# One order of work for blocks 1 to 7 of the first feed-forward of a macaron layer

### Which function is being tuned?

```python
x = x + 0.5 * ffn(layernorm(x), W_r, W_k, W_v, mu_r, mu_k)
x = x + attention(layernorm(x), w_q, w_k, w_v, w_o)
x = x + 0.5 * ffn(layernorm(x), W_r, W_k, W_v, mu_r, mu_k)

def ffn(x, W_r, W_k, W_v, mu_r, mu_k):
    x_prev = concatenate([zeros, x[:, :-1, :]], axis=1)
    xr = mu_r * x + (1.0 - mu_r) * x_prev
    xk = mu_k * x + (1.0 - mu_k) * x_prev
    r = sigmoid(einsum('btc,dc->btd', xr, W_r))
    k = einsum('btc,dc->btd', xk, W_k)
    return r * einsum('btc,dc->btd', square(relu(k)), W_v)
```

### What does the change do?

Blocks 1 to 7 get one order on every engine. VectorE: the last two gates of the block before, the statistics of four tokens' tiles, then of four keys' tiles, the first gate, the difference, the second gate, both mixes, the edge. ScalarE: the eight relus, four token norms, two gates, four key norms, two gates. SyncE: four turns, then four keys, each with a load of x behind it. GpSimd: adds as the gates come, with the roots between them. The loads of the fold weights (`av`, `ao`) are issued in two halves, and block 4 uses the buffers of r that blocks 0 to 3 use.

```diff
@@ -259,7 +259,7 @@
         return xn2_last[t - NT + 4] if t >= NT - 4 else xn2[t % 2]
 
     def r_buf(n, m):
-        return r_first[m - 2] if n < 4 and m >= 2 else ff(n)["r"][m % 2]
+        return r_first[m - 2] if n < 5 and m >= 2 else ff(n)["r"][m % 2]
 
     pr = [nc.alloc_psum_tensor(f"ps{k}", [128, 1024], F32) for k in range(4)]
 
@@ -357,8 +357,8 @@
         e.wait_ge(nrm_done[1], t + 1)
         if t // 4 == 4:
             for m in (2, 3):
-                wait_emptied(e, ("v", 3, m))
-            e.wait_ge(add_done, 16)
+                wait_emptied(e, ("v", 4, m))
+            e.wait_ge(add_done, 20)
         elif t // 4 == 6:
             for k in (22, 23):
                 e.wait_ge(x1_st[k % XS], 16 * (k // XS + 1))
@@ -382,24 +382,13 @@
         for t in range(8, XS):
             sp_x(e, t)
         for n in range(1, NB):
-            if n == 1:
-                for t in range(8, 12):
-                    sp_turn(e, t)
-                for t in range(2):
-                    sp_keys(e, t)
-                    sp_x(e, XS + t)
-            for m in (2, 3):
+            for m in range(4):
+                sp_turn(e, 4 * n + 4 + m)
+            for m in range(4):
                 sp_keys(e, 4 * n - 4 + m)
-            for m in (2, 3):
                 sp_x(e, 4 * n + 8 + m)
-            sp_turn(e, 4 * n + 8)
-            sp_turn(e, 4 * n + 9)
-            for m in range(2):
-                sp_keys(e, 4 * n + m)
-                sp_x(e, 4 * n + 12 + m)
-                sp_turn(e, 4 * n + 10 + m)
-        sp_keys(e, NT - 2)
-        sp_keys(e, NT - 1)
+        for t in range(NT - 4, NT):
+            sp_keys(e, t)
 
     def sp_probs(e, i):
         wid = chunks(i)
@@ -488,8 +477,8 @@
     def pool_weights(e, nm, dst, k, h):
         e.dma_start(out=dst[:, 1024 * k:1024 * k + 1024], in_=wd[nm][:, 1024 * k:1024 * k + 1024]).then_inc(h, 16)
 
-    def pool_fold(e, nm, dst, h):
-        for j in range(4):
+    def pool_fold(e, nm, dst, h, lo=0, hi=4):
+        for j in range(lo, hi):
             e.dma_start(out=dst[:, 2048 * j:2048 * j + 2048], in_=wd[nm][:, 2048 * j:2048 * j + 2048]).then_inc(h, 16)
 
     def pool_rstd(e, k, o):
@@ -519,16 +508,22 @@
         else:
             e.dma_start(out=rows(out_hbm, 4 * BLK[n] + m), in_=x[:]).then_inc(out_st[m], 16)
 
-    def pool_fold_loads(e):
-
-        n = NB - 1
-        for t in (20, 21, 24, 25):
+    def pool_fold_first(e):
+
+        for t in (20, 21):
+            e.wait_ge(x1_st[t % XS], 16 * (t // XS + 1))
+        e.wait_ge(nrm_done[1], 22)
+        pool_fold(e, "av", gv, g_ld["v"], 0, 2)
+        e.wait_ge(xnf_ld, 64 * (NB - 2))
+        pool_fold(e, "ao", go, g_ld["o"], 0, 2)
+
+    def pool_fold_rest(e):
+        wait_full(e, ("k", NB - 1, 7))
+        pool_fold(e, "ao", go, g_ld["o"], 2, 4)
+        for t in (24, 25):
             e.wait_ge(x1_st[t % XS], 16 * (t // XS + 1))
         e.wait_ge(nrm_done[1], 26)
-        pool_fold(e, "av", gv, g_ld["v"])
-        wait_full(e, ("k", n, 7))
-        e.wait_ge(xnf_ld, 64 * (n - 1))
-        pool_fold(e, "ao", go, g_ld["o"])
+        pool_fold(e, "av", gv, g_ld["v"], 2, 4)
 
     def pool_ffn1(e):
         e.memset(half[:], -0.5).then_inc(half_set, 1)
@@ -559,38 +554,32 @@
         pool_rstd1(e, 11)
         pool_add(e, 0, 2)
         pool_add(e, 0, 3)
-        pool_rstd(e, 1, 0)
-        pool_rstd(e, 1, 1)
-        pool_add(e, 1, 0)
-        pool_rstd(e, 1, 2)
-        pool_add(e, 1, 1)
-        pool_rstd(e, 1, 3)
-        pool_rstd1(e, 12)
-        pool_rstd1(e, 13)
-        pool_add(e, 1, 2)
-        pool_rstd(e, 1, 4)
-        pool_rstd(e, 1, 5)
-        pool_add(e, 1, 3)
-        pool_rstd1(e, 14)
-        pool_rstd1(e, 15)
+        for t in range(4):
+            pool_rstd(e, 1, t)
         for n in range(2, NB):
-            if n > 2:
-                pool_add(e, n - 1, 3)
-            pool_rstd(e, 1, 4 * n - 2)
-            pool_rstd(e, 1, 4 * n - 1)
-            pool_rstd1(e, 4 * n + 8)
-            pool_rstd1(e, 4 * n + 9)
             if n == NB - 1:
-                pool_fold_loads(e)
-            pool_add(e, n, 0)
-            pool_add(e, n, 1)
+                pool_fold_first(e)
+            if n < 6:
+                pool_add(e, n - 1, 0)
+                pool_add(e, n - 1, 1)
             for m in range(2):
-                pool_rstd(e, 1, 4 * n + m)
-                pool_rstd1(e, 4 * n + 10 + m)
-            pool_add(e, n, 2)
+                if n >= 6:
+                    pool_add(e, n - 1, 2 + m)
+                pool_rstd1(e, 4 * n + 4 + 2 * m)
+                pool_rstd1(e, 4 * n + 5 + 2 * m)
+                if n < 6:
+                    pool_add(e, n - 1, 2 + m)
+            for m in range(4):
+                pool_rstd(e, 1, 4 * n - 4 + m)
+            if n == NB - 1:
+                pool_fold_rest(e)
+            if n >= 5:
+                pool_add(e, n, 0)
+                pool_add(e, n, 1)
+        pool_add(e, NB - 1, 2)
         pool_add(e, NB - 1, 3)
-        pool_rstd(e, 1, NT - 2)
-        pool_rstd(e, 1, NT - 1)
+        for t in range(NT - 4, NT):
+            pool_rstd(e, 1, t)
         wait_full(e, ("v", NB - 1, 3))
         pool_fold(e, "ak", gk, g_ld["k"])
         wait_full(e, ("M", 15))
@@ -983,47 +972,28 @@
         dve_edge(e, 1)
         for t in range(8, 12):
             dve_stats1(e, t)
-        dve_stats2(e, 0)
-        dve_stats2(e, 1)
-        dve_gate(e, 1, 0)
-        dve_diff_all(e, 2)
-        dve_gate(e, 1, 1)
-        dve_xk(e, 2, 0, 8)
-        dve_xr(e, 2, 0, 8)
-        dve_edge(e, 2)
-        for m in (2, 3):
-            dve_gate(e, 1, m)
-            dve_stats2(e, m)
+        for t in range(4):
+            dve_stats2(e, t)
         for n in range(1, NB):
             if n > 1:
-                if n > 2:
-                    dve_gate(e, n - 1, 3)
-                dve_stats2(e, 4 * n - 2)
-                dve_stats2(e, 4 * n - 1)
-                dve_stats1(e, 4 * n + 8)
-                dve_stats1(e, 4 * n + 9)
-                if n + 1 < NB:
-                    dve_diff_all(e, n + 1)
-                    dve_xk(e, n + 1, 0, 8)
-                    dve_xr(e, n + 1, 0, 5)
-                dve_gate(e, n, 0)
-                if n + 1 < NB:
-                    dve_xr(e, n + 1, 5, 8)
-                dve_gate(e, n, 1)
-                if n + 1 < NB:
-                    dve_edge(e, n + 1)
-                for m in range(2):
-                    dve_stats2(e, 4 * n + m)
-                    dve_stats1(e, 4 * n + 10 + m)
-                dve_gate(e, n, 2)
-            else:
-                dve_stats1(e, 12)
-                dve_stats1(e, 13)
-                dve_stats2(e, 4)
-                dve_stats2(e, 5)
-                dve_stats1(e, 14)
-                dve_stats1(e, 15)
+                dve_gate(e, n - 1, 2)
+                dve_gate(e, n - 1, 3)
+                for m in range(4):
+                    dve_stats1(e, 4 * n + 4 + m)
+                for m in range(4):
+                    dve_stats2(e, 4 * n - 4 + m)
+            dve_gate(e, n, 0)
+            if n + 1 < NB:
+                dve_diff_all(e, n + 1)
+            dve_gate(e, n, 1)
+            if n + 1 < NB:
+                dve_xk(e, n + 1, 0, 8)
+                dve_xr(e, n + 1, 0, 8)
+                dve_edge(e, n + 1)
+        dve_gate(e, NB - 1, 2)
         dve_gate(e, NB - 1, 3)
+        dve_stats2(e, NT - 4)
+        dve_stats2(e, NT - 3)
         dve_fold(e, "M", M, 1, 4)
         dve_stats2(e, NT - 2)
         dve_stats2(e, NT - 1)
@@ -1163,7 +1133,7 @@
         o = 4 * n + m
         p, h = wait_filled(e, ("r", n, m))
         if o >= 4:
-            e.wait_ge(add_done, o - 1 if o >= 18 else o - 3)
+            e.wait_ge(add_done, o - 1 if o >= 22 else o - 3)
         e.activation(r_buf(n, m)[:], p, AF.Sigmoid).then_inc(h, 1)
 
     def act_ffn1(e):
@@ -1188,45 +1158,22 @@
             act_gate(e, 0, m)
         for t in (6, 7):
             act_norm1(e, t)
-        for oc in range(8):
-            act_relu(e, 1, oc)
-        for t in range(8, 12):
-            act_norm1(e, t)
-        for m in range(4):
-            act_gate(e, 1, m)
-            if m % 2 == 1:
-                act_norm2(e, m - 1)
-                act_norm2(e, m)
-        for oc in range(8):
-            act_relu(e, 2, oc)
-        act_norm1(e, 12)
-        act_norm1(e, 13)
-        act_gate(e, 2, 0)
-        act_norm2(e, 4)
-        act_norm2(e, 5)
-        act_norm1(e, 14)
-        act_gate(e, 2, 1)
-        act_norm1(e, 15)
-        for n in range(2, NB):
-            if n > 2:
-                for oc in range(8):
-                    act_relu(e, n, oc)
-            act_norm2(e, 4 * n - 2)
-            act_norm2(e, 4 * n - 1)
-            if n > 2:
-                act_gate(e, n, 0)
-                act_gate(e, n, 1)
-            act_norm1(e, 4 * n + 8)
-            act_norm1(e, 4 * n + 9)
+        for n in range(1, NB):
+            for oc in range(8):
+                act_relu(e, n, oc)
```

(14 more changed lines are left out.)

### Where does the old version spend its time?

The page is one execution under the profiler, slowest core; times in us unless marked ns, Lnnn a source line. Parts: engine busy times, 40 slices in busy tenths (PEclk is TensorE's granted clock), DMA queues, the critical chain, the costliest instruction groups (busy, mean ns, idle before and its releaser), DMA issues.

```text
span 1450.3 us, 20759 instructions; the slowest of 8 cores (1445.9 to 1450.3 us)
## 1 busy us (share of the span) xinstructions
PE 1415.9 (98%) x6772; PEld 654.9 (45%) x6772; DVE 685.9 (47%) x1287; ACT 523.1 (36%) x852; POOL 369.1 (25%) x450
## 2 busy tenths in 40 slices
PE   7999599999999999999999999999999999999998
PEld 5444244444444444444444444444444444444443
DVE  6676888862300013433433435353566655544442
ACT  2455355455222323232232333233334433333322
POOL 4154455444400000000111111111233333223331
PEclk9999799999999999999999999999999999999999
DMA  8856565536860000443433434553588474355521
GB/s 164 188 145 142 144 167 153 159 88 133 161 106 0 0 1 15 96 109 82 116 90 93 101 92 103 127 139 95 134 197 231 151 191 103 119 143 146 146 102 73
DMA packets 205513, 172.13 MB, mean 119 GB/s; under 512 B 170448, under 2 KB 170448, under 8 KB 205408
## 3 DMA queue, kind: packets, MB, share of 16 engines
q1 hardware_dynamic: 179632, 92.05, 27.3%
q0 software_dynamic: 25312, 78.66, 20.3%
q10 hardware_dynamic: 464, 0.11, 0.0%
HBM read 92.38 MB, written 58.75 MB: 104 GB/s over the span
## 4 chain that ended last, share of the span: by engine, by line
PE 88%; DVE 4%; DMA 3%; issue 2%; POOL 1%; SPq 1%; ACT 1%; DVEq 0%; ACTq 0%; POOLq 0%
PE ps L821 15%; PE ps L840 15%; PE ps L661 13%; PE ps L648 13%; PE ps L654 13%; PE ps L810 8%; PE ps L798 8%; PE ps L785 4%; DMA wr<-wr 2%; DVE xk L911 1%; DVE bn L883 1%; SPq L353 1%; DMA xs<-x 1%; DVE xr L911 1%; DVE xr L902 0%
## 5 line engine op out<-in xcount | busy, mean ns | idle before, releaser
L661 PE MATMUL ps<-wv,relu 128*128 128x512 bf16 x1008 | 225.2, 382 | 17.0 <-DVE r L967 16.3
L840 PE MATMUL ps<-V,pT 128*128 128x512 bf16 x1056 | 233.1, 379 | 0.0
L821 PE MATMUL ps<-K,Q 128*128 128x512 bf16 (+3 forms) x1152 | 233.1, 361 | 0.0
L654 PE MATMUL ps<-wr,xr 128*128 128x512 bf16 x1024 | 226.2, 379 | 1.8 <-DMA wr<-wr 1.8
L648 PE MATMUL ps<-xk,wk 128*128 128x512 bf16 x1024 | 224.9, 380 | 1.4 <-ACT relu L1158 1.1
L1248 ACT ACTIVATE pc<-ps,nmax 128x512 bf16<-128x512 f32 (+1 forms) x144 | 93.7, 651 | 273.4 <-DVE nmax L1048 187.7
L821 PEld LDWEIGHTS ps<-K,Q 128*128 128x128 bf16 x1152 | 110.6, 98 | 122.1
L661 PEld LDWEIGHTS ps<-wv,relu 128*128 128x128 bf16 x1008 | 98.8, 98 | 138.1 <-issue 21.7
L840 PEld LDWEIGHTS ps<-V,pT 128*128 128x128 bf16 x1056 | 102.3, 98 | 120.8 <-issue 0.3
L648 PEld LDWEIGHTS ps<-xk,wk 128*128 128x128 bf16 x1024 | 100.2, 98 | 122.9 <-issue 3.2
L654 PEld LDWEIGHTS ps<-wr,xr 128*128 128x128 bf16 x1024 | 100.2, 98 | 122.8 <-issue 2.3
(11 more groups left out here) (66 smaller groups left out, 1109.9 us busy)
## 6 DMA issues: line engine op xcount, KB each, us to landing
x<-S_x SPq DMA_DIRECT2D x64, 512.0 KB, 3.9
xs<-x SPq DMA_DIRECT2D x32, 512.0 KB, 5.0
S_x<-xs POOLq DMA_DIRECT2D x32, 512.0 KB, 3.4
S_x<-x POOLq DMA_DIRECT2D x32, 512.0 KB, 4.3
out<-x POOLq DMA_DIRECT2D x30, 512.0 KB, 4.5
S_n<-xn POOLq DMA_DIRECT2D x32, 256.0 KB, 5.8
wk<-wk POOLq DMA_DIRECT2D x16, 256.0 KB, 6.5
wr<-wr POOLq DMA_DIRECT2D x16, 256.0 KB, 9.1
```

The lines of the kernel that those rows point to most:

```text
L654: t = e.matmul(bank(b + h), c3(F["xr"][n % 2])[:, c, 128 * m:128 * m + 128], c3(F["wr"], 1024)[:, c, 512 * h:512 * h + 512], start=(c == 0 ...
L661: t = e.matmul(bank(b + h), c3(F["relu"])[:, c, 128 * m:128 * m + 128], c3(F["wv"], 1024)[:, c, 512 * h:512 * h + 512], start=(c == 0), st ...
L821: t = e.matmul(bank(p)[:, 0:w], q3[:, k, 128 * (i % 4):128 * (i % 4) + 128], K[:, c, k, 0:w], start=(k == 0), stop=(k == 7 and c < len(wid ...
L840: t = e.matmul(bank(p + h), c3(pT[g % RING], 128)[:, j, :], V[:, 4 * c + j, 512 * h:512 * h + 512], start=(a == 0 and j == 0), stop=(a == ...
```

### What were the times without the change?

| | us |
|---|---|
| measured, median of 3 runs | 1547.5 (1457.37 to 1579.98) |
| the profiled execution's own time | 1451.89 |
| its span on the slowest core | 1450.3 |
| PE busy in the span | 1415.9 (98%) |
| DVE busy | 685.9 (47%) |
| ACT busy | 523.1 (36%) |
| POOL busy | 369.1 (25%) |

### What was expected?

TensorE was taken to set the end in blocks 1 to 7; block 2 would end at 151.2 us instead of 171.06, so 19.8 us go and the profiled 1451.9 becomes about 1432. Predicted 1434 us, range 1425 to 1455.

### Faster or slower?

New time over old: 0.9846, so faster.

| | before | after |
|---|---|---|
| median of 4 runs, us | 1502.43 (1456.95 to 1579.98) | 1447.91 (1434.18 to 1678.78) |
| the two fastest runs, us | 1456.95, 1457.37 | 1434.18, 1437.39 |
| ratio | 1 | 0.9846, 95% interval 0.9804 to 0.9887 |

A forecast was written before the change was run, and what follows sets the result against it.

The forecast's parts named there:

- The sum: Block 2 ends at 109.83 + 41.4 = 151.2 us instead of 171.06, so 19.8 us go.
- The reference: Whole kernel: the profiled 1451.9 us becomes about 1432, repeated runs spread a little higher; 1434 us predicted.
- The cause of the gap: Block 2: TensorE waited 16.30 us for VectorE's gate (2,0), late by statistics ahead of it waiting 7.59 us for x.
- The slack of the next xk: End of a block: the next xk is ready some 6 us before TensorE wants it.
- the last tile read in block 2: The x tiles of block 2 land some 4 us before VectorE wants them.
- blocks 3 to 7 kept 41.4 us each: VectorE has some 36 us of work in 41.4 a block, so the order should hold in blocks 3 to 7.
- The rival: xk 6 us late in six blocks, fold waiting 8 us: 44 us lost against 20, 1476 us; slower by over 2%: 0.05.

### Why was the prediction right about the stretch and wrong in its reference?

**The main cause.** Before, TensorE had one long gap in blocks 1 to 7: in block 2 it waited 16.3 us for VectorE's gate (2,0), and its clock fell in that gap. The change closed it: six blocks from block 2 to the fold took 248.6 us instead of 268.4, and the time fell by 1.5% (ratio 0.9846, 0.9804 to 0.9887). What closed it is the lists of several engines put in step, not one move. With VectorE's gates of block 2 alone moved early, the six blocks took 270.3 us, for the wait turned up at the next k product (8.6 us for xk, 5.6 us for a sigmoid). With VectorE's statistics of block 1 alone moved early they took 263.1, and with both moves 264.9 (waits of 4.3 us for xk and 6.8 us for the same sigmoid). Undone one at a time in the changed kernel, the gates' place cost 8 us (256.8), and SyncE's list, with keys and loads again between the token turns, cost 35 (283.9), more than the whole gain, as those keys' norms now stand behind ScalarE's gates. The lists of ScalarE and GpSimd were not undone alone, so their shares are not shown.

**The sum: right.** The prediction took what block 2 lasted beyond the 41.4 us of each later block, 19.8 us, as what would go, with no wait put in its place. On core 7 the six blocks gave 268.43 - 248.63 = 19.8. The ratio gave 1.54% of 1457 us, 22.4 us, with an interval of 16.5 to 28.6. The 2.6 us beyond 19.8 lie within that interval, and the traces have no place for them: block 2 began at 107.8 us before and after (median of the cores, after without 4 and 5), and from the fold to the end the cores took 1072.0 to 1072.9 us before and no less after.

**The reference: wrong.** The figure of 1434 us was worked out from the profiled execution, "the profiled 1451.9 becomes about 1432; repeated runs spread a little higher". That step failed: repeated runs did not spread a little. After, two took 1434.18 and 1437.39 us, close to the figure, and two 1458.43 and 1678.78; before, they went from 1456.95 to 1579.98, with medians of 1547.5 (three runs) and 1502.43 (four). Beside those medians, 1434 reads as a gain of 7.3% or 4.6%, three to five times the measured 1.5%. The sum itself forecast 19.8 of 1451.9, 1.4%, which is also what the chance of 0.81 for a change within 2% says, and that ratio should have been the forecast, said of whichever time before it is held against. That the median after, 1447.91, lies between 1425 and 1455 is luck: it is the mean of 1437.39 and 1458.43.

**The cause of the gap: too simple.** The prediction blamed the statistics ahead of gate (2,0) and an x tile that landed 7.6 us late, behind relus held up by other statistics, done after block 2's mixes. With these last ones alone moved early, the statistics ahead of the gate still waited 8.1 us for loads of x (10.3 before), gate (2,0) came only 5.6 us earlier (44.9 instead of 50.5 us after the block's start) and 5.3 of 19.8 us were gained. The difference and thirteen mixes stood ahead of that gate as well; the prediction put the mixes behind the gate, but did not count them in the cause. With the gates moved ahead of them, they became late in their turn: xk kept TensorE waiting 8.6 us, and its eight mixes took 9.7 us instead of 5.4, as GpSimd's adds, which wait for the gates, now ran beside them. That SyncE's list decides when the difference can start was not in the prediction.

**The slack of the next xk: more than half of it missing.** The prediction had the mixed input of the next block, xk, done some 6 us before TensorE wants it. It was done 2.2 us before in block 2 (144.48 against 146.73) and 0.3 us in block 1 (105.04 against 105.30); on another core TensorE waited 0.2 us for it. The mis-sized term is the mix: eight of xk took 7.49 and 9.44 us, not 5.4, as the change puts GpSimd's adds beside them. With the adds held back until the mixes were done they took 5.38, and the slack was 4.2 and 5.5 us.

**Right beside it.** Gate (2,0) started when its product came, 24.4 us into the block; no statistics waited for a load of x, and the last tile read in block 2 landed 9.5 us before it was wanted (102.64 + 6.6 against 118.71 us), where 4 had been counted; blocks 3 to 7 kept 41.4 us each. The rival, xk late in six blocks and the fold late, did not happen: on core 7 the last of the fold weights was issued by 338.4 us and landed some 8 us later, and the fold started at 353.93 without a wait.

### What carries over to other kernels?

When a wait comes from one engine's place in its list, moving that place shows the next list that is late: check at every engine on the loop (here VectorE's gates, ScalarE's sigmoids, SyncE's turns) what stands ahead of the instruction that feeds the next stage, before counting the gain of one move. Look, too, at what the moved work sets free beside it, as the early gates did with GpSimd's adds. Price a gap of TensorE as the wait plus the slower matmuls behind it (5.16 + 1.98 us, and 16.30 + 2.45 us here). Where the measured times of one kernel lie far apart, forecast a ratio, and give a time only together with the run it is counted from.

### What did the runs show of the hardware?

A mix on VectorE nearly stops while GpSimd adds. Timelines of VectorE and GpSimd in the changed kernel, core 7:

```profile
95.60 9.44 DVE L900 SCALAR_TENSOR_TENSOR xk<-xr,mu_sb,xnf 128x512 bf16<-128x512 bf16 x8
...
136.99 7.49 DVE L900 SCALAR_TENSOR_TENSOR xk<-xr,mu_sb,xnf 128x512 bf16<-128x512 bf16 x8
...
95.25 2.36 POOL L504 TENSOR_TENSOR xs<-xs,r 128x1024 f32<-128x1024 f32 x1
98.80 2.36 POOL L504 TENSOR_TENSOR xs<-xs,r 128x1024 f32<-128x1024 f32 x1
...
137.24 2.71 POOL L504 TENSOR_TENSOR xs<-xs,r 128x1024 f32<-128x1024 f32 x1 [2.61 <-DVE r L956]
```

In the first case adds run beside the mixes for 97.61 - 95.60 and 2.36 us, 4.37 in all, and the mixes take 9.44 - 5.38 = 4.06 us longer; in the second 2.71 us of add cost 2.11 us. With the adds elsewhere the mixes take 5.38 us. The Trainium skill, in the page "SBUF — State Buffer", in the section on SBUF's two sides, says that VectorE and GpSimd share one pair of ports as an exclusive lock, taken by a VectorE instruction with two SBUF inputs against one of GpSimd that reads SBUF, and that whichever starts first blocks the other for the whole instruction. The trace comes near that, with 0.93 and 0.78 us of mix lost for each us of add; and the add that began in the midst of the mixes took 2.71 us instead of 2.36. It goes the other way as well: with both of VectorE's moves in the kernel before, a root of GpSimd that elsewhere takes 0.55 us took 2.65 beside VectorE's difference, which ran from 140.92 to 143.22 us.

```profile
140.98 2.65 POOL L499 TENSOR_TENSOR rstd<-ve,half 128x1 f32<-128x1 f32 x1 [1.45 <-DVE ve L887]
```

TensorE's clock fell over a gap of 5.16 us, in the changed kernel with block 2's first gates late: TensorE had been busy throughout at 1.00 (2.4 GHz) from 130 to 139 us, and from 145 to 150 us, after the gap, the mean granted clock was 0.61, between that level and 0.50 (1.2 GHz), and 32 matmuls took 9.05 us instead of 7.07.
